# Attention in groups of three query blocks instead of four, with score tiles of 1536 columns instead of 1024

**Trace summary.** One profiled execution on the slowest core, in us unless ns is written; L12 is line 12 of the kernel. 1 busy time (PEld: TensorE's weight loads), 2 busy tenths in 40 slices (PEclk: granted clock), 3 DMA queues, 4 the chain that ended last, 5 costly groups with the idle time before them and its releaser, 6 DMA issues.

```text
span 3259.5 us, 56204 instructions; the slowest of 8 cores (3123.4 to 3259.5 us)
## 1 busy us (share of the span) xinstructions
PE 3037.5 (93%) x21699; PEld 1693.8 (52%) x21699; DVE 845.1 (26%) x1929; ACT 1184.8 (36%) x1503; POOL 65.6 (2%) x85
## 2 busy tenths in 40 slices
PE   1799999999999999999999998999989999999997
PEld 0344444444554444454466666666666665444443
DVE  2203222223115333311222222222222222333332
ACT  0110100100201222221388888888888882000000
POOL 1000000000000000000000000000000000000000
PEclk9999999999999999999999999999999999999999
DMA  9922322231563332339511112111121132444432
GB/s 149 173 68 53 85 78 59 78 84 46 127 126 59 96 91 59 84 87 247 161 53 53 53 53 92 55 55 53 53 89 58 54 119 82 152 178 161 162 137 96
DMA packets 132479, 311.38 MB, mean 96 GB/s; under 512 B 10179, under 2 KB 104932, under 8 KB 120420
## 3 DMA queue, kind: packets, MB, share of 16 engines
q1 hardware_dynamic: 85588, 237.12, 20.5%
q0 software_dynamic: 46608, 70.39, 14.1%
HBM read 259.91 MB, written 117.96 MB: 116 GB/s over the span
## 4 chain that ended last, share of the span: by engine, by line
PE 71%; ACT 20%; issue 3%; DMA 3%; DVE 1%; another core or an unknown queue 1%; ACTq 0%; SPq 0%; DVEq 0%; POOLq 0%
PE acc L670 26%; ACT mem L1093 20%; PE acc L662 13%; PE scp L784 13%; PE scp L723 6%; PE acc L745 4%; PE scp L780 3%; PE acc L706 3%; PE scp L615 2%; DMA mem<-xb 1%; DMA ac_scr<-mem 0%; DMA ems<-e_mat 0%; DMA mem<-xo_scr 0%; PE scp L636 0%
## 5 line engine op out<-in xcount | busy, mean ns | idle before, releaser
L1093 ACT ACTIVATE mem<-scp 128x1024 bf16<-128x1024 f32 x1088 | 966.2, 946 | 138.4 <-PE scp L723 116.0
L670 PE MATMUL acc<-mem 128*128 128x512 bf16 (+1 forms) x4096 | 890.3, 374 | 18.4 <-DVE mem L835 11.0
L745 PE MATMUL acc<-mem 128*128 128x129 bf16 x7936 | 635.3, 221 | 41.3 <-DVE mem L980 38.4
L723 PE MATMUL scp<-mem 128*128 128x512 bf16 (+1 forms) x2640 | 609.7, 327 | 49.5 <-ACT mem L1093 47.7
L745 PEld LDWEIGHTS acc<-mem 128*128 128x128 bf16 x7936 | 529.6, 98 | 223.3 <-issue 52.6
L670 PEld LDWEIGHTS acc<-mem 128*128 128x128 bf16 x4096 | 394.3, 98 | 441.0 <-issue 28.3
L784 PE MATMUL scp<-mem 128*128 128x512 bf16 x1984 | 448.4, 379 | 0.0
L662 PE MATMUL acc<-mem 128*128 128x512 bf16 x1984 | 438.3, 379 | 0.0
L784 PEld LDWEIGHTS scp<-mem 128*128 128x128 bf16 x1984 | 194.2, 98 | 234.1
L662 PEld LDWEIGHTS acc<-mem 128*128 128x128 bf16 x1984 | 191.5, 98 | 219.8
L723 PEld LDWEIGHTS scp<-mem 128*128 128x128 bf16 x2640 | 190.3, 97 | 147.9 <-issue 86.3
(11 more groups left out here) (63 smaller groups left out, 802.8 us busy)
## 6 DMA issues: line engine op xcount, KB each, us to landing
mem<-xb SPq DMA_DIRECT2D x31, 1024.0 KB, 7.0
out<-mem SPq DMA_DIRECT2D x31, 1024.0 KB, 4.8
mem<-v_scr SPq DMA_DIRECT2D x16, 999.8 KB, 7.1
mem<-xb POOLq DMA_DIRECT2D x31, 512.0 KB, 7.3
mem<-xq POOLq DMA_DIRECT2D x31, 512.0 KB, 6.2
mem<-kt_scr SPq DMA_DIRECT2D x16, 992.0 KB, 5.0
mem<-qu_scr SPq DMA_DIRECT2D x16, 992.0 KB, 9.3
v_scr<-mem SPq DMA_DIRECT2D x28, 516.0 KB, 4.5
```

The source lines that it names most:

```text
L670: mm = E.matmul(pf[n % 4][:, 0: sub * 128], wblk(R0, i // 4)[:, dc * 512 + (i % 4) * 128: dc * 512 + (i % 4 + 1) * 128], xnt(b)[:, dc * CH ...
L723: mm = E.matmul(scp[n % 2][:, col: col + nb * 128], kth(P, b)[:, k * 128:(k + 1) * 128], qth(P, b)[:, q0: q0 + nb * 128], start=True, stop ...
L745: mm = E.matmul(o_acc(s, q), ptp(n)[:, c0: c0 + 128], vth(P, h % 2)[:, k * 129:(k + 1) * 129], start=(k == 0 and q % 2 == 0), stop=(k == s ...
L1093: E.activation(out=ptp(n)[:, 0:w], in_=scp[n % 2][:, 0:w], func=AF.Exp, bias=-C_SHIFT, scale=SCALE).then_inc(s_ex, 1)
```

**Old kernel.**

| what | value |
|---|---|
| time, median of 3 runs | 3259.97 us |
| the profiled execution: its time, and the span of its slowest core (core 0) | 3261.18 us, 3259.5 us |
| spans of cores 0, 1, 2, 3 | 3259.5, 3148.9, 3123.4, 3235.5 us |
| spans of cores 4, 5, 6, 7 | 3249.9, 3150.2, 3126.0, 3231.8 us |
| core 0, busy: TensorE, ScalarE, VectorE | 3037.5 (93%), 1184.8 (36%), 845.1 us (26%) |
| core 0, first and last score matmul | 1603.5 us, 2705.2 us |

**Reference program.**

```python
xn = layernorm(x)                                  # x: [2, 8192, 2048] f32
# attention, 16 heads of 128; q is reshaped without a transpose:
q = (xn @ Wq + bq).reshape(b, h, t, dh)
k = (xn @ Wk + bk).reshape(b, t, h, dh).transpose(0, 2, 3, 1)
v = (xn @ Wv + bv).reshape(b, t, h, dh).transpose(0, 2, 1, 3)
weights = softmax(q @ k / sqrt(dh) + causal_mask)
attn = (weights @ v).transpose(0, 2, 1, 3).reshape(b, t, h * dh) @ Wo + bo
# a routed low-rank layer: 32 slots of rank 16, the top 2 kept, gates g
ffn = (einsum(g, xn @ U) @ V) * (0.9 + 0.2 * (g @ sigmoid(attr @ Wa)))
return x + attn + ffn
```

**Change tried.** Attention gets its own grouping `ag`, of at most three query blocks. Core 0 and core 4 take the groups in the order first, last, second, last but one, and so on. A tile holds 12 units in three banks, two tiles alternate in six banks, and an accumulator takes one bank. A score matmul still ends at a bank's edge, so with groups of three its pieces are 3, 1, 2, 2, 1 and 3 units wide. The output of a group is transposed one tile earlier (TLAG), and is stored into a scratch ordered by block. By the code's own loops, over 16 heads:

| core | groups before, after | tiles before, after | score matmuls before, after | units |
|---|---|---|---|---|
| 0 | 128, 176 | 1088, 736 | 2640, 4096 | 7936 |
| 1 | 64, 80 | 1184, 816 | 3008, 4736 | 9360 |
| 2 | 48, 64 | 1056, 704 | 2592, 4160 | 8240 |
| 3 | 32, 48 | 992, 656 | 2016, 3904 | 7744 |

```diff
+        self.nag = -(-self.n // 3)
+        edges = [a + self.n * x // self.nag for x in range(self.nag + 1)]
+        self.ag = [(s, t - s) for s, t in zip(edges, edges[1:])]
+        if a == 0:
+            x = self.ag
+            self.ag = [x[i // 2] if i % 2 == 0 else x[-1 - i // 2] for i in range(len(x))]
...
-        for s, nb in self.og:
+        for s, nb in self.ag:
             us = [(k, q) for k in range(s) for q in range(nb)]
             us += [(s + t, q) for t in range(nb) for q in range(t, nb)]
             tiles = []
-            for x in range(0, len(us), 8):
-                part, pieces, tri = us[x:x + 8], [], []
+            for x in range(0, len(us), 12):
+                part, pieces, tri = us[x:x + 12], [], []
...
-        acc = [e(nc.psum_tensor(f"acc{i}", [128, 1024], F32)) for i in range(2)]
...
-        scp = [e(nc.psum_tensor(f"scp{i}", [128, 1024], F32)) for i in range(2)]
...
+        ps = e(nc.psum_tensor("ps", [128, 4096], F32))
...
+        def scp(n):
+            return ps[:, 1024 + n % 2 * 1536: 1024 + (n % 2 + 1) * 1536]
...
         def ptp(n):
-            return mem[:, R4 + (n % NPT) * 1024: R4 + (n % NPT + 1) * 1024]
+            return mem[:, R4 + (n % NPT) * 1536: R4 + (n % NPT + 1) * 1536]
...
         LAG = 3
-        TLAG = LAG + 2
+        TLAG = LAG + 1
...
         def o_acc(s, b):
-            return acc[s % 2][:, 256 * b: 256 * b + 129]
+            return ps[:, s % 2 * 512 + 129 * b: s % 2 * 512 + 129 * (b + 1)]
...
-                E.dma_start(out=ac_scr[:, (G * H + h) * 512:(G * H + h) * 512 + w],
-                            in_=obt(s % 2)[:, 0:w]).then_inc(s_acs[s % 2], 16)
+                E.dma_start(out=ac_scr.rearrange("p (i h r) -> p i h r", h=H, r=128
+                                                 )[:, s0 - P.a: s0 - P.a + nb, h, :],
+                            in_=obt(s % 2)[:, 0: nb * 128].rearrange("p (i r) -> p i r", r=128)
+                            ).then_inc(s_acs[s % 2], 16)
...
-                E.activation(out=ptp(n)[:, 0:w], in_=scp[n % 2][:, 0:w], func=AF.Exp,
+                E.activation(out=ptp(n)[:, 0:w], in_=scp(n)[:, 0:w], func=AF.Exp,
                              bias=-C_SHIFT, scale=SCALE).then_inc(s_ex, 1)
```

More of the change, by code:

```diff
@@ L101, in __init__ @@
             self.nd.append(self.nd[-1] + (k in "VU"))
+        self.nag = -(-self.n // 3)
[4 more added lines that the diff above has]
+            self.ag = [x[i // 2] if i % 2 == 0 else x[-1 - i // 2] for i in range(len(x))]
+        self.lastag = [max(x for x, (s, nb) in enumerate(self.ag)
+                           if s < s4 + n4 and s4 < s + nb)
+                       for s4, n4 in self.og]
         self.tiles = []
-        for s, nb in self.og:
+        for s, nb in self.ag:
             us = [(k, q) for k in range(s) for q in range(nb)]
@@ L122, in __init__ @@
             self.tiles.append(tiles)
-        self.tl = [(h, G, i, len(self.tiles[G])) for h in range(H) for G in range(self.ng)
+        self.tl = [(h, G, i, len(self.tiles[G])) for h in range(H) for G in range(self.nag)
                    for i in range(len(self.tiles[G]))]
@@ L126, in __init__ @@
         self.tph = sum(len(t) for t in self.tiles)
-        self.ngrp = H * self.ng
+        self.ngrp = H * self.nag
         self.lastt = [x for x, (h, G, i, ng) in enumerate(self.tl) if i == ng - 1]
@@ L201, in build_nc @@
     gu_scr = nc.dram_tensor("gu_scr", [128, NGMAX * JC * 512], BF16, kind="Internal").ap()
-    ac_scr = nc.dram_tensor("ac_scr", [128, NGMAX * H * 512], BF16, kind="Internal").ap()
+    ac_scr = nc.dram_tensor("ac_scr", [128, NOMAX * H * 128], BF16, kind="Internal").ap()
     with ExitStack() as ctx:
@@ L243, in build_nc @@
         rsm = e(nc.sbuf_tensor("rsm", [128, 8 * NOMAX], F32))
-        acc = [e(nc.psum_tensor(f"acc{i}", [128, 1024], F32)) for i in range(2)]
-        acc_bf = [a.bitcast(BF16) for a in acc]
-        pf = [acc[i // 2][:, (i % 2) * 512:(i % 2 + 1) * 512] for i in range(4)]
-        scp = [e(nc.psum_tensor(f"scp{i}", [128, 1024], F32)) for i in range(2)]
[L249 to L252, removed]
+        ps = e(nc.psum_tensor("ps", [128, 4096], F32))
+        ps_bf = ps.bitcast(BF16)
+        pf = [ps[:, i * 512:(i + 1) * 512] for i in range(4)]
+        spf = [ps[:, (4 + i) * 512:(5 + i) * 512] for i in range(4)]
+        lgp = ps[:, 3072:4096]
+        awp = ps[:, 3584:4096]
+        gtp = ps_bf[0:S, 4096:8192]
+        def scp(n):
+            return ps[:, 1024 + n % 2 * 1536: 1024 + (n % 2 + 1) * 1536]
         def trp(b):
-            return scp_bf[0][:, 1024 * b: 1024 * b + 512]
+            return ps_bf[:, (4 + b) * 1024: (4 + b) * 1024 + 512]
         def sem(name):
@@ L327, in ptp @@
         def ptp(n):
-            return mem[:, R4 + (n % NPT) * 1024: R4 + (n % NPT + 1) * 1024]
+            return mem[:, R4 + (n % NPT) * 1536: R4 + (n % NPT + 1) * 1536]
         def obn(i):
-            return mem[:, R4 + 4096 + i * 512: R4 + 4096 + (i + 1) * 512]
+            return mem[:, R4 + 6144 + i * 384: R4 + 6144 + (i + 1) * 384]
         def obt(i):
-            return mem[:, R4 + 5120 + i * 512: R4 + 5120 + (i + 1) * 512]
+            return mem[:, R4 + 6912 + i * 384: R4 + 6912 + (i + 1) * 384]
         bo_b = memf[:, R4 // 2: R4 // 2 + D]
@@ L355, in build_nc @@
         LAG = 3
-        TLAG = LAG + 2
+        TLAG = LAG + 1
         NRT = 18
         def o_acc(s, b):
-            return acc[s % 2][:, 256 * b: 256 * b + 129]
+            return ps[:, s % 2 * 512 + 129 * b: s % 2 * 512 + 129 * (b + 1)]
         def o_tr(s, b):
-            return acc_bf[s % 2][:, 512 * b + 264: 512 * b + 264 + 128]
+            return ps_bf[:, s % 2 * 1024 + 128 * b: s % 2 * 1024 + 128 * (b + 1)]
         s_pl = sem("place")
@@ L511, in ac_load @@
             def ac_load(G):
-                E.dma_start(out=group_cols(acg(G % 2), G, H),
-                            in_=group_cols(ac_scr[:, G * H * 512:(G + 1) * H * 512], G, H)
+                w = P.og[G][1] * H * 128
+                E.dma_start(out=acg(G % 2)[:, 0:w],
+                            in_=ac_scr[:, G * H * 512: G * H * 512 + w]
                             ).then_inc(s_acl[G % 2], 16)
@@ L528, in sync_program @@
             for s in range(P.ngrp):
-                h, G = s // P.ng, s % P.ng
-                w = P.og[G][1] * 128
-                if G == P.ng - 1 and h + 2 < H:
+                h, G = s // P.nag, s % P.nag
+                s0, nb = P.ag[G]
+                if G == P.nag - 1 and h + 2 < H:
                     E.wait_ge(s_pv, (h + 1) * P.tph)
@@ L536, in sync_program @@
                     E.dma_start(out=bo_b, in_=bo_i).then_inc(s_bo, 16)
-                if h == H - 1 and 1 <= G <= 2:
-                    ac_stored(s - 1)
-                    ac_load(G - 1)
+                for g in range(2):
+                    if h == H - 1 and G == P.lastag[g] + 1:
+                        ac_stored(s - 1)
+                        ac_load(g)
                 E.wait_ge(s_oev, s + 1)
-                E.dma_start(out=ac_scr[:, (G * H + h) * 512:(G * H + h) * 512 + w],
-                            in_=obt(s % 2)[:, 0:w]).then_inc(s_acs[s % 2], 16)
+                E.dma_start(out=ac_scr.rearrange("p (i h r) -> p i h r", h=H, r=128
+                                                 )[:, s0 - P.a: s0 - P.a + nb, h, :],
+                            in_=obt(s % 2)[:, 0: nb * 128].rearrange("p (i r) -> p i r", r=128)
+                            ).then_inc(s_acs[s % 2], 16)
                 if h == H - 1 and G == 0:
@@ L547, in sync_program @@
             ac_stored(P.ngrp - 1)
-            if P.ng == 2:
+            if P.lastag[1] == P.nag - 1:
                 ac_load(1)
@@ L685, in tensor_program @@
                         mm = E.transpose(
-                            scp_bf[o // 16][0:S, o % 16 * 128:(o % 16 + 1) * 128],
+                            gtp[:, o * 128:(o + 1) * 128],
                             gbf(P)[:, o * S:(o + 1) * S], ids[:])
@@ L720, in scores @@
                     E.wait_ge(s_gxc, P.ng * JC)
+                    E.wait_ge(s_dev, P.nd[P.npg + P.ng * JC])
                 for col, k, b0, nb in P.tiles[G][i][1]:
-                    q0 = G * 512 + b0 * 128
-                    mm = E.matmul(scp[n % 2][:, col: col + nb * 128],
+                    q0 = (P.ag[G][0] - P.a + b0) * 128
+                    mm = E.matmul(scp(n)[:, col: col + nb * 128],
                                   kth(P, b)[:, k * 128:(k + 1) * 128],
@@ L730, in p_v @@
                 h, G, i, ng = P.tl[n]
-                s = h * P.ng + G
-                s0 = P.og[G][0]
+                s = h * P.nag + G
+                s0 = P.ag[G][0]
                 if P.tiles[G][i][2]:
@@ L746, in p_v @@
                                       vth(P, h % 2)[:, k * 129:(k + 1) * 129],
-                                      start=(k == 0 and q % 2 == 0), stop=(k == s0 + q),
+                                      start=(k == 0 and q == 0), stop=(k == s0 + q),
```

(16 more changed lines are left out.)

**Estimate beforehand.** ScalarE's exponential was taken as attention's bound. Core 0: 3260 - 41 - 50 = 3170 us; core 3: 3235 - 39 = 3196 us, the slowest; with a little lost to TensorE, 3200 us, range 3165 to 3235.

**Outcome.** The edit saved 1.3% of the run time.

The kernel became a little faster: the ratio of its time to that of the kernel before is 0.9869, with a 95% interval from 0.9848 to 0.9891. Two runs took 3215.66 and 3218.45 us, against 3259 to 3263 us before. Two more runs, at 3394 and 3718 us, and one of the kernel before, at 3619 us, went with a lower granted clock on whole dies; such runs are left out here and in all that follows. The profiled execution took 3215.66 us.

What follows compares the result with a forecast made beforehand.

Steps and rivals of the forecast that it cites:

- ScalarE's exponential, in fewer and larger instructions: Attention: about 0.116 us fixed cost per exponential is saved; 336 fewer on core 3 give 39 us.
- the strongest way to end slower: 128-column pieces and group-end waits make TensorE the bound: 0.15 us more per tile, 110 us on core 0, about 3340 us.
- The step that failed: Exponential's time per instruction: estimated at 1.40 us for 1536 columns instead of 1.45, from 0.836 ns a column.
- the same term: Core 0's attention: 352 fewer exponentials, each saving its fixed cost, give 41 us.
- the additional score matmuls cost nothing: TensorE in attention: about 1.5 to 2 times as many score matmuls for the same columns, counted as nothing.
- core 0 would gain 50 us more at its group ends: Core 0's attention: most of the 38 us eviction wait and some other bubbles go, 30 to 70 us more.
- core 3 become the last: Core ends: core 3 near 3196 us becomes slowest, core 0 near 3170 us, most of core 0's gain hidden.
- The turn of long and short: Core 0's group order: alternation removes most of the 38 us eviction wait, within the 30 to 70 us.
- the stores off the path: Output stores: packets get smaller, but off the path; no time was given for them.

**Why the prediction was right, and where it was not.**

The forecast was 3200 us, from 3165 to 3235; the kernel took 3216 and 3218 us. Direction and range held, but that they did is in part luck. The forecast had core 3 last, at 3196 us, and core 0 at 3170 us. Measured, core 0 was last, at 3212 us, and core 3 ended at 3167 us. Two terms that were off by 30 to 50 us, on different cores and in opposite directions, brought the slowest core close to where it was said to be.

**The main cause: ScalarE's exponential, in fewer and larger instructions, on a path that ScalarE paces.** That part was right. With tiles of 1024 columns put back alone, the kernel's time was again that of the kernel before (ratio 0.9995, from 0.9955 to 1.0035), and core 3's attention took 964 us instead of 883. With about half of the V matmuls left out, core 3's attention hardly moved, before the change (951 for 955 us) or after it (879 for 883 us), though TensorE then idled over 100 us. ScalarE sets the pace on core 3 in both kernels, although TensorE reads busy throughout. That also settles the strongest way to end slower that the forecast named, TensorE as the bound at 0.15 us more per tile: it did not happen. (Its sum does not come out either: 3260 + 110 is 3370 us with the exponential's gain lost, not 3340, and core 0's group ends are 1.4 times as many, 176 for 128, not twice.)

**The size of that term was too small on core 3: 39 us forecast, 71.5 measured.** The forecast took the slope from mean durations, 0.836 ns a column, and made 1.40 us for 1536 columns. (From its own rows the fixed part is 0.969 - 0.856 = 0.113 us and not 0.116, which changes the 39 us by one.) Measured by the pace with TensorE slack, 1024 columns take 0.957 us and 1536 take 1.344 us. For 8 units that is 0.957 against 1.344/1.5 = 0.896 us; times 7744/8 = 968 that makes 59 us, and 14 us of ScalarE's idle time went as well. The step that failed was adding 512 columns at the slope of durations to the mean pace at 1024. At 1024 columns the pace is not one number: it goes 0.92 and 0.99 us in turn, and 0.92 plus 512 columns at 0.836 ns is 1.35, close to the measured 1.34. The larger tile saved the fixed cost of an instruction, and the slow turns went with it. Why every second instruction of 1024 columns took 0.07 us more was not found. By the run with only the tiles put back, the tile is worth even more on core 3, 81 us, and the rest of the change costs it 9. On core 0 the same term was forecast at 41 us; ScalarE's busy time fell by 49.5.

The Trainium skill, "ScalarE: Activation LUTs", section "What ACT_TABLE_LOAD costs", gives an ACTIVATE with immediate scale and bias 186 ns and 0.833 ns a column, with an overlap of 93 ns between neighbours. The durations agree: 1022 and 1449 ns here for 1024 and 1536 columns, 1039 and 1466 as estimates by the page. The pace does not quite: the page's figures make an estimate of 0.946 and 1.373 us, here it is 0.957 and 1.344, so that the page would halve the gain. The measurement decides.

**That the additional score matmuls cost nothing held on core 3, with the larger tile.** With 3904 score matmuls for 2016 there, TensorE kept up with ScalarE's 1.34 us a tile, and its row for the scores shows 2.9 us of idle time in all. It is not shown in general: with tiles of 1024 columns put back and all else as changed, core 1's attention took 39 us more than before the change, and core 3's 9 us more. In the changed kernel the larger tile outweighs this on every core.

**That core 0 would gain 50 us more at its group ends, and core 3 become the last, was wrong.** The V matmuls' wait for an eviction fell as said, 38.4 to 13.6 us. But ScalarE's idle time on core 0 stayed, 138.4 us before and 138.1 after, for a new wait took its place: TensorE idled 49.6 us ahead of the transposes for VectorE's normalisation, which was 0.4 us before. The forecast priced the wait that goes and not the earlier transposes (four tiles behind the last tile instead of five) nor VectorE's order. With one swap, the normalisation ahead of the masks that wait for a later exponential, that wait fell to 1.7 us, core 0's span from 3212 to 3161 us, and the kernel's time to 3171 and 3173 us, with core 3 the last at 3169 us. With the transposes one tile later, where the groups allow it, the wait fell to 4.9 us and core 0's span to 3173 us. So the forecast's picture of core 3 at the end needed one more thing that the change did not have.

**The turn of long and short was taken for a gain, and is what pays for the smaller groups.** In plain order core 0 took 3300 us, 88 more, with 84.8 us of waits for evictions and 99.2 us of evictions waiting for stores. Core 0 has 176 group ends where it had 128, and its shortest groups are a single tile of 3 units. That a group of three gives less time to hide an end than a group of four is argued from this and not shown by a run of its own. The forecast also put the stores off the path; in turn they are (4.2 us of waits), in plain order they are not. The gain shown for core 0 is the exponential's, and the group ends, all in all, came out even.

**What to carry to other kernels.**

When two engines both look busy through a loop, leave half of one's work out and watch the time: here it told in one run which of them paces it, and at what pace. When a change shortens the distance between a producer and its consumer (here the transposes, one tile earlier), look at what stands ahead of the producer in its own engine's order, because an engine that is 27% busy can still be late if it is made to wait for something else first. A saving on the engine that sets the pace counts in full only on the cores where nothing else stops it; price each core apart.

**What the runs showed that was not expected.**

ScalarE's pace at 1024 columns out of PSUM alternates, 0.92 and 0.99 us an instruction, with TensorE both full and half idle; at 1536 columns it is an even 1.34 us. The turns are back when only the tiles of 1024 columns are put back. And with all V matmuls there, TensorE goes at that same pace on core 3 with no gap recorded. From the timeline after the change:

```profile
2604.18 0.82 PE L746 MATMUL ps<-mem 128*128 128x384 bf16 x6
...
2605.52 0.82 PE L746 MATMUL ps<-mem 128*128 128x384 bf16 x6
...
2606.86 0.82 PE L746 MATMUL ps<-mem 128*128 128x384 bf16 x6
```

Neither engine shows a wait there, so these rows alone can't say which is the bound; it looked like TensorE, and the halved V matmuls showed that it is ScalarE. How much TensorE has to spare at full work was not measured.
